# A graph network's third layer: node jobs started earlier, a ring of four chunks, the fill's mask in PSUM, ten rows of the last stage fetched ahead

## What was changed

The jobs of the third layer are put in another order: two node jobs come first, then for each chunk the next two node jobs and the chunk's edge job, and the last edge job stands alone at the end. TensorE issues three of a job's eight first-layer matmuls ahead and the other five in one piece. The gathered conical rows get a ring of four chunks in the same memory. The mask of `fill` is no longer written by ScalarE to SBUF (896 columns) but by VectorE to PSUM, 12 features (336 columns) wide, and the scan is cut into three by it. At the end of the third layer GpSimd waits for the stores and gathers ten of the 28 rows of the last stage's first chunk. In the last stage the first chunk is centered ahead of its one-hot rows of edge types, and their second part comes behind the norm.

```diff
+def by_blocks(mask):
+
+
+    wide = mask.shape[1]
+
+    def blocks(n):
+        for lo in range(0, n, wide):
+            hi = min(n, lo + wide)
+            yield slice(lo, hi), flat(mask[:, 0:hi - lo])
+
+    return blocks
+
+
+def mask_in(bank):
+
+
+    n = (512 - P - F) // C
+    return bank[:, P + F:P + F + n * C].rearrange("p (f t) -> p f t", t=C)
+
+
+def set_mask(nc, mask, flags, c):
+
+    nc.vector.tensor_copy(mask, bc_tile(flags[:, part(c)], mask.shape[1]))
...
 AHEAD = 5
+AHEAD_LAST = 10
 
 
 def ring_of(g, w):
 
     return g.ring[:, 0:2 * C * XW].rearrange("p (a k) -> p a k", a=2)[:, :, 0:C * w].rearrange("p a (t f) -> p a t f", f=w)
+
+
+SLOTS = 4
+
+
+def narrow_ring(g):
+
+    return g.ring[:, 0:SLOTS * C * CON].rearrange("p (a t f) -> p a t f", a=SLOTS, f=CON)
 
 
...
-            gather_rows(pool, g.T2, ring_of(g, CON)[:, 1], g.posI, 1, g.rows["f"][1], hi=AHEAD)
+            gather_rows(pool, g.T2, narrow_ring(g)[:, 1], g.posI, 1, g.rows["f"][1], hi=AHEAD)
...
-        ring, gm = ring_of(g, CON), sb("con_by_feature", [P, CON, C])
+        ring, gm = narrow_ring(g), sb("con_by_feature", [P, CON, C])
...
-        more, ends = sb("mask_after", [P, F, C]), sb("ends", [P, F, C])
+        ends = sb("ends", [P, F, C])
...
+        more = mask_in(pm)
...
-        jobs = [job for c in range(EC) for job in (("n", 2 * c), ("n", 2 * c + 1), ("e", c))]
+        filled, all_turned, rowed, back = (S(x) for x in ("filled", "all_turned", "rowed", "back"))
+        jobs = [("n", 0), ("n", 1)]
+        for c in range(EC):
+            jobs += [("n", 2 * c + 2), ("n", 2 * c + 3)] if c + 1 < EC else []
+            jobs += [("e", c)]
...
-                if c > 1:
-                    pool.wait_ge(ring_free, c - 1)
-                gather_rows(pool, g.T2, ring[:, c % 2], g.posI, c, rows[c % 2], lo=AHEAD if c == 1 else 0,
+                if c >= SLOTS:
+                    pool.wait_ge(ring_free, c - SLOTS + 1)
+                gather_rows(pool, g.T2, ring[:, c % SLOTS], g.posI, c, rows[c % SLOTS], lo=AHEAD if c == 1 else 0,
                             hi=C - NEAR if c in UNITS else C)
+            pool.wait_ge(ring_free, EC)
+            for b in range(2):
+                pool.wait_ge(n_stored[b], 32 * (NC // 2))
+            pool.wait_ge(e_stored, 16 * EC)
+            gather_rows(pool, g.T3, ring_of(g, F)[:, 0], g.posI, 0, g.rows["g"][0], hi=AHEAD_LAST)
 
...
-            def first(j):
-                (kind, k), b = jobs[j], j % 2
+            def total_of(j):
+                b = j % 2
                 dve.wait_ge(here[b], landed(j))
                 nc.vector.tensor_reduce(flat(total), sums[:, b].rearrange("p r t w -> p (t w) r"), AX.X, ALU.add)
                 dve.drain()
+
+            def combine(j):
...
+            def first(j):
+                total_of(j)
+                combine(j)
+
...
-                dve.wait_ge(rows[c % 2], GAT * (c // 2 + 1) - 16 * NEAR * len([k for k in UNITS if k <= c and k % 2 == c % 2]))
+                near = len([k for k in UNITS if k <= c and k % SLOTS == c % SLOTS])
+                dve.wait_ge(rows[c % SLOTS], GAT * (c // SLOTS + 1) - 16 * NEAR * near)
...
-                dve.wait_ge(more_set, c + 1)
+                set_mask(nc, more, g.more0, c)
                 dve.wait_ge(e_stored, 16 * (c + 1))
                 dve.drain()
-                fill_back(nc, dve, more[:], g.by_feature(c), ends[:])
+                for fs, m in by_blocks(more)(F):
+                    nc.vector.tensor_tensor_scan(flat(g.by_feature(c)[:, fs])[:, ::-1], m[:, ::-1], flat(ends[:, fs])[:, ::-1],
+                                                 0.0, ALU.mult, ALU.add)
                 dve.drain().then_inc(filled, 1)
 
-            first(0)
-            first(1)
-            for c in range(EC):
-                j = 3 * c
-                late = c + 1 == EC
-                if late:
-                    second(j)
-                    fill(c - 1)
-                    second(j + 1)
+            def carried_sums(c):
                 own_sums(c)
                 cr.chain(dve, c, g.preall[0:CON, c, :])
                 cr.arrive(dve, c)
                 sum_with_carry(nc, dve, g, cr.pc, run[:], c, own[:])
-                if not late:
-                    second(j)
+
+            first(0)
+            first(1)
+            second(0)
+            first(2)
+            second(1)
+            first(3)
+            for c in range(EC - 1):
+                j = 3 * c + 2
+                nodes = j + 3 < J - 1
+                carried_sums(c)
+                second(j)
                 first(j + 2)
-                if not late:
+                if nodes:
                     first(j + 3)
-                    second(j + 1)
-                    if c:
-                        fill(c - 1)
+                second(j + 1)
+                if c:
+                    fill(c - 1)
+                if nodes:
                     first(j + 4)
                 second(j + 2)
                 dve.drain()
+            total_of(J - 1)
+            fill(EC - 2)
+            carried_sums(EC - 1)
+            combine(J - 1)
+            second(J - 1)
+            dve.drain()
             fill(EC - 1)
             nc.vector.memset(frow[:, EC * P:], 0.0)
...
-            def mask_after(c):
-                if c:
-                    act.wait_ge(filled, c)
-                nc.scalar.copy(more[:], bc_tile(g.more0[:, part(c)], F)).then_inc(more_set, 1)
+            def copy_mask(c):
+                if c:
+                    act.wait_ge(cr.owned, c)
+                nc.scalar.copy(mask[:], bc_tile(g.same0[:, part(c)], CON)).then_inc(masked, 1)
 
             for j in range(2):
                 load(j)
-            for c in range(EC):
-                j = 3 * c
-                if c:
-                    act.wait_ge(cr.owned, c)
-                nc.scalar.copy(mask[:], bc_tile(g.same0[:, part(c)], CON)).then_inc(masked, 1)
-                hidden(j, range(2 if c else 0, 8))
+            copy_mask(0)
+            hidden(0, range(8))
+            hidden(1, range(2))
+            out(0)
+            hidden(1, range(2, 8))
+            hidden(2, range(2))
+            out(1)
+            for c in range(EC - 1):
+                j = 3 * c + 2
+                if c:
+                    copy_mask(c)
+                hidden(j, range(2, 8))
                 hidden(j + 1, range(2))
                 out(j)
                 hidden(j + 1, range(2, 8))
-                if c + 1 < EC:
-                    hidden(j + 2, range(2))
+                hidden(j + 2, range(2))
                 out(j + 1)
-                if c + 1 == EC:
-                    mask_after(c)
-                hidden(j + 2, range(2 if c + 1 < EC else 0, 8))
-                if j + 3 < J:
+                hidden(j + 2, range(2, 8))
+                if c + 2 < EC:
                     hidden(j + 3, range(2))
+                else:
+                    copy_mask(EC - 1)
                 out(j + 2)
-                if c + 1 < EC:
-                    mask_after(c)
+            hidden(J - 1, range(8))
+            out(J - 1)
...
-                hidden(j, range(2, 6))
+                hidden(j, range(3, 8))
                 if j:
                     pe.wait_ge(out_sb, j)
                 out(j, 0)
-                hidden(j, range(6, 8))
                 if carry is not None:
                     cr.turn(pe, carry, run[:, :, C - 1])
                 if more:
-                    hidden(j + 1, range(2))
+                    hidden(j + 1, range(3))
                 out(j, 1).then_inc(out_done, 1)
                 if carry is not None:
                     cr.turn_back(pe, carry)
 
-            hidden(0, range(2))
-            for c in range(EC):
-                j = 3 * c
-                if c + 1 < EC:
-                    step(j, carry=c)
-                    step(j + 1)
-                else:
-                    step(j)
-                    step(j + 1, more=False)
-                    cr.turn(pe, c, run[:, :, C - 1])
-                    cr.turn_back(pe, c)
-                    hidden(j + 2, range(2))
-                step(j + 2, more=j + 3 < J)
+            hidden(0, range(3))
+            step(0)
+            step(1)
+            for c in range(EC - 1):
+                j = 3 * c + 2
+                step(j, carry=c)
+                step(j + 1)
+                step(j + 2, more=c + 2 < EC)
+            cr.turn(pe, EC - 1, run[:, :, C - 1])
+            cr.turn_back(pe, EC - 1)
+            hidden(J - 1, range(3))
+            step(J - 1, more=False)
...
-        rows, scattered = [SW("rows0"), SW("rows1")], [SW("scattered0"), SW("scattered1")]
+        rows, scattered = g.rows["g"], [SW("scattered0"), SW("scattered1")]
...
-                gather_rows(pool, g.T3, ring[:, c % 2], g.posI, c, rows[c % 2])
+                gather_rows(pool, g.T3, ring[:, c % 2], g.posI, c, rows[c % 2], lo=0 if c else AHEAD_LAST)
...
+            ns = center(0)
             one_hot(0, 0)
```

(36 more changed lines are left out.)

## The program it belongs to

```python
# third layer, h = relu(layernorm(x))
radial, conical = h[:, :16], h[:, 16:]
rows, cols = concat([i, j]), concat([j, i])          # every edge both ways
neighbor_sum = segment_sum(conical[cols], rows, N)
deg = clip(segment_sum(ones, rows, N), 1)[:, None]
x = x + relu(concat([radial, neighbor_sum / deg]) @ W1 + b1) @ W2 + b2

# fourth layer, h = relu(layernorm(x)), x_src = h[src], y_dst = h[dst]
msg = einsum("eb,ebo->eo", w_comp[etype], einsum("ei,bio->ebo", x_src, weight))
a = tanh(relu(sum((x_src @ A1_w.T + A1_b) * (y_dst @ A2_w.T + A2_b + rel_emb[etype]), -1) / sqrt(32)))
nei = segment_sum(a[:, None] * msg, dst, N)          # then a self loop, a ReLU, and x is added
```

## The kernel as it stood

| What | Value |
|---|---|
| median of 3 runs | 4531.26 us (4530.95 to 4535.24) |
| the profiled execution's own time | 4521.31 us |
| its span | 4519.6 us |
| mean granted clock of TensorE | 0.691 |
| VectorE busy, whole span | 2981.2 us (66%) |
| GpSimd busy, whole span | 3346.6 us (74%) |
| TensorE busy, whole span | 2330.4 us (52%) |
| ScalarE busy, whole span | 955.7 us (21%) |
| first and last VectorE instruction of the third layer start at | 2957.10 us and 3462.61 us |
| first matmul result of the last stage used by VectorE at | 3517.34 us |
| VectorE busy in 3050 to 3350 us | 80.76, 82.43 and 82.28 us of each 100 |

### Profiler output for the unedited kernel

How to read it: one execution, slowest core, us unless ns; L and a number is a source line. 1 busy time by engine, 2 the same in 40 slices (tenths; PEclk the granted TensorE clock), 3 DMA queues, 4 the chain that set the end, 5 groups by cost and what they waited for, 6 DMA issues and landing times. The chain is left out here.

```text
span 4519.6 us, 38613 instructions
## 1 busy us (share of the span) xinstructions
PE 2330.4 (52%) x9656; PEld 1491.6 (33%) x9656; DVE 2981.2 (66%) x3975; ACT 955.7 (21%) x1485; POOL 3346.6 (74%) x3131
## 2 busy tenths in 40 slices
PE   6740167766777830000533332068883676767663
PEld 6730144444555520000533332023221443434431
DVE  9986477776888846666311111068884899999995
ACT  0002122212555521111000000045552111111110
POOL 7777777774777757776688888877773777777776
PEclk9975555555899965555555555589996877777776
DMA  1025444442444432222122222255552111111110
GB/s 31 14 67 158 102 97 101 97 96 70 163 164 161 149 100 70 68 68 67 15 6 6 6 6 6 5 162 174 179 181 74 30 27 32 30 28 29 30 30 9
DMA packets 353504, 328.33 MB, mean 73 GB/s; under 512 B 228075, under 2 KB 300342, under 8 KB 352076
## 3 DMA queue, kind: packets, MB, share of 16 engines
q1 hardware_dynamic: 84640, 230.35, 14.3%
q0 software_dynamic: 143616, 45.45, 10.7%
q10 hardware_dynamic: 125024, 50.06, 4.9%
HBM read 170.38 MB, written 156.58 MB: 72 GB/s over the span
## 5 line engine op out<-in xcount | busy, mean ns | idle before, releaser
L549 POOL DMA_INDIRECT ring<-x_table,pos x784 | 777.6, 992 | 347.6 <-issue 243.6
L1489 POOL DMA_INDIRECT sum_table<-e_add_rows,e_add_idx x392 | 612.7, 1563 | 119.7 <-issue 117.8
L2077 PE MATMUL g_pX<-w,g_h_T 128*128 128x512 f32 x784 | 444.1, 717 | 159.4 <-DVEq L1931 159.3
L1895 POOL DMA_INDIRECT out_x<-g_out_rows,end_index x392 | 412.7, 1053 | 122.5 <-issue 119.2
L549 POOL DMA_INDIRECT ring<-h_table,src x392 | 406.1, 1036 | 129.9 <-issue 123.9
L549 POOL DMA_INDIRECT ring<-g_table,pos x392 | 376.6, 961 | 160.7 <-issue 124.2
L549 POOL DMA_INDIRECT ring<-con_table,pos x372 | 384.0, 1032 | 144.6 <-issue 112.7
L348 POOL DMA_INDIRECT x_dst<-in_x,dst x392 | 373.3, 952 | 130.9 <-issue 130.6
L1795 PE MATMUL f_pH<-f_T,w2in 128*128 128x448 f32 x672 | 307.5, 598 | 217.8 <-DVE f_T L1662 217.8
L1544 PE MATMUL e_pS<-e_values,e_equal 128*128 128x18 f32 x784 | 169.8, 379 | 383.8 <-DVEq L1518 318.7
L168 ACT ACTIVATE norm_sq<-norm_xc 128x896 f32<-128x896 f32 x168 | 157.0, 949 | 843.9 <-DVE norm_xc L141 658.3
(11 more groups left out here) (349 smaller groups left out, 5073.2 us busy)
## 6 DMA issues: line engine op xcount, KB each, us to landing
f_sums<-sum_table ACTq DMA_DIRECT2D x126, 238.0 KB
sum_table<-c_zero SPq DMA_DIRECT2D x39, 715.0 KB
rows_near<-con_table SPq DMA_DIRECT2D x1536, 0.1 KB
g_table<-c_g SPq DMA_DIRECT2D x42, 448.0 KB, 2.7
rows_near<-con_table ACTq DMA_DIRECT2D x1024, 0.1 KB
h_table<-a_xp SPq DMA_DIRECT2D x28, 560.0 KB, 3.4
a_x<-in_x SPq DMA_DIRECT2D x28, 448.0 KB, 5.9
b_h_node<-h_table ACTq DMA_DIRECT2D x28, 448.0 KB, 5.1
```

Source lines behind the costliest of these rows:

```text
L549: pool.indirect_dma_start(out=ring[:, t, :], out_offset=None, in_=table, in_offset=bass.IndirectOffsetOnAxis(ap=idx[:, c * C + t:c * C + t ...
L1489: pool.indirect_dma_start(out=g.sums[b], out_offset=bass.IndirectOffsetOnAxis(ap=aidx[:, c % 2, t:t + 1], axis=0), in_=add[:, c % 2, t, :] ...
L1895: pool.indirect_dma_start(out=g.out, out_offset=bass.IndirectOffsetOnAxis(ap=g.endI[:, n:n + 1], axis=0), in_=out[:, c % 2, t, :], in_offs ...
L2077: last = nc.tensor.matmul(pX[d % 2][:, j * 512:(j + 1) * 512], tsb[:, 0, quad], g.w3[:, (2 * d + j) % 4, :], start=True, stop=True)
```

## Measured

New time over old: 1.0115, so slower.

The kernel became slower: 4583.36 us (median of 4 runs, 4581.93 to 4584.84) against 4532.41 us for the kernel before in the same runs, a ratio of 1.0115 (95% interval 1.0101 to 1.0129), some 51 us. The profiled execution of the changed kernel has a span of 4581.7 us at a mean granted clock of 0.687.

The account below looks back on a forecast made before the run. VectorE was taken to set the pace to the end. From 4531 us, 6 us off the third layer (15 gained, 9 for the mask) and 10 off the last stage's start gave 4515 us, range 4503 to 4527.

Parts of the forecast that it names:

- The carry's wait stays.: Third layer, VectorE ahead of the own sums: the 30.9 us wait for TensorE's carry stays, matmuls still standing between the transposes.
- Starting the node jobs earlier saves 15 us of waiting for ScalarE.: Third layer, VectorE ahead of the transposes back: earlier node jobs remove 15 of 17.0 us of waiting for ScalarE.
- The mask costs 9 us.: Third layer's fill: VectorE's mask copy and the scan cut in three add 0.65 us a chunk, 9 us over 14.
- Four chunks of ring bring nothing by themselves.: Third layer, GpSimd's gathers: the ring of two chunks stalls nobody, so four chunks gain nothing by themselves.
- About 10 us arrive at the last stage.: Start of last stage: ten rows fetched earlier save 12.6 us, less perhaps 1 us showing and a 1.28 us one-hot step.
- a risk of 5 us: End of third layer: the prefetch might hold up the stage's end, so that only 5 us of its gain arrive.
- The worst case that the prediction allowed for: Whole kernel, 4549 us: mask costs 2 us a chunk (28 us), TensorE's order saves only 5, prefetch brings 5.

## Review

### Why the prediction was wrong

Forecast was a gain of 16 us, 6 in the third layer and 10 at the start of the last stage; measured was a loss of 51 us. The main cause is TensorE's new order: it issues three first-layer matmuls of the next job, instead of two, between the two transposes that carry the running sum from chunk to chunk, and VectorE waits for the second transpose; the second half of a job's output stands behind the same three. With nothing but two in place of three the changed kernel fell from 4583.36 to 4555.96 us, and the kernel before with nothing but the new order rose from 4530.21 to 4560.62 us: 27 and 30 us, a good half of the loss. The second cause is the new order of the jobs: the two ends of the layer take 112.7 to 117.6 us in all five kernels that have it and 97.6 to 98.2 us in the three that have not; it was not run by itself. The third is the fill's mask: put alone into the kernel before it cost 13 us, and with TensorE's order put back, taking the mask off VectorE as well gave 7 us, with intervals that overlap. The ten rows ahead gave 1.4 us back in the trace and 6 us by the times.

- **"The carry's wait stays."** This is the step that failed. It was read as a fixed price because matmuls stand between the transposes before and after; how many, and at which clock they run, was not asked. VectorE's wait ahead of the own sums went from 33.1 to 63.7 us. A third matmul came in, and as it no longer ran ahead of the turn (the first transpose), TensorE was done earlier: it sat idle for 66.3 us ahead of the 14 turns instead of 28.0. In a chunk of the middle its matmuls between the transposes ran at a granted clock of 0.52 instead of 1.00 and took 4.70 us instead of 1.72. The Trainium skill, on the page "TensorE: Matmul & The Clock Gate", in the section "Loop structure matters more than you think", says that the loop nest decides whether matmuls stay at the fast clock, and that a long wait for a DMA between matmuls makes TensorE go cold. The traces agree for a wait for VectorE: with idle times near 2.1 us ahead of the turn most turns took 0.28 us, and with 4.2 us or more most took 0.38 us. Idle time alone does not decide: with TensorE's order put back a turn behind 3.60 us took 0.28 us and one behind 3.24 us took 0.39 us, and in the kernel before the wait for the carry was 2.1 us in 10 of 13 chunks and 3.8 us in three whose idle times were hardly longer. Two parts of the change lengthened the idle time: the third matmul (66.3 us with it, 54.0 with two) and the mask on VectorE (28.0 to 42.7 us when put alone into the kernel before); 13 us more stand at the first and the last turn, where the order of the jobs is another.
- **"Starting the node jobs earlier saves 15 us of waiting for ScalarE."** This failed too. The waits ahead of the outputs' transposes doubled instead, from 32.4 to 63.1 us over the layer. About half of the growth is TensorE's order again: from the first to the thirteenth carried sum these waits went from 14.3 to 28.4 us, and with two matmuls ahead they were 16.1. There VectorE's order of work is the same before and after but for the mask; two node jobs were only moved from the layer's end to its start. The other half is at the ends, where they went from 17.0 to 33.7 us. At the start the outputs of these two jobs stood alone: 8.65 and 6.34 us of waiting. At the end 7.06 us took the place of 3.44 and 1.20. With both TensorE's order and the mask put back, a chunk took 34.3 us, as before (34.0), and the layer was still 21.5 us longer, some 18 us of it at the ends.
- **"The mask costs 9 us."** Its instructions do: 14 copies of 0.500 us, 7.0 us, and 1.4 us for the cut scan (14 times 2.12 less 2.02). The copy was forecast at 0.35 to 0.45 us from a copy inside SBUF that takes 0.384 us for 448 columns; 336 columns to PSUM take longer than those. The Trainium skill's page "VectorE: DVE Perf Modes", section "Why PSUM operands drop a tier", has fp32 operations with an operand in PSUM at the single rate; 1.49 ns a column here against 0.86 in SBUF agrees, though a copy inside SBUF that swaps the layout also takes 0.53 us for 448 columns, and the mask's source repeats 28 columns, so that the layout may have a part in it. Missed was what the longer work does to TensorE: put alone into the kernel before, the mask raised the wait for the carry from 33.1 to 45.2 us and the time by 13 us.
- **"Four chunks of ring bring nothing by themselves."** This held as far as the trace shows: GpSimd's gathers of conical rows have 110.1 us of idle time in both kernels, the same to the tenth. The ring was not run alone.
- **"About 10 us arrive at the last stage."** The ten rows ran while VectorE ended the layer, and showed 1.1 us, as forecast. But GpSimd began the next stage 8.3 us after the last of them, where it took 0.9 us behind VectorE before. That the end of a stage could be held up had been seen as a risk of 5 us. The first rows were in use 1.4 us earlier than with the ten rows left out, in the trace. The time without them was 6 us longer; of the other 5 us, 3.3 are a slower clock in the last stage's first matmuls, which other kernels with the ten rows had too, and the rest is not explained.

The worst case that the prediction allowed for, 4549 us, also missed: it had a dear mask and a late prefetch, and saw in TensorE's order at worst a smaller gain.

### What to carry to other kernels

Before more work is put between two steps that another engine waits for, read what stands between them now and at which granted clock it runs; a wait "for TensorE" is a sum of matmuls, and here the same two took 1.72 us at the full clock and 3.24 us at the lower one, behind a longer idle time. Work that is finished earlier on one engine can leave it idle where the chain passes through it: one matmul less ahead of the turn was 11 to 12 us more idle time over the 14 turns. Moving jobs from the end of a stage to its start cost 15 to 20 us here, since nothing else stood beside them at the start; price the start as well as the end.

### What the runs showed that was not expected

- The end of a stage is held up by GpSimd gathers that were issued last: 8.3 us behind ten of them in all four kernels that gather them, 5.6 us where five conical rows are gathered at the end of the stage ahead of the third layer (in both kernels), and 0.30 us on VectorE with the ten rows left out. That their landing is what is waited for would fit, and was not tested by itself.
- In the middle of the layer, in all kernels with two matmuls between the transposes, the carry's wait lies near 2.1 us, or from 3.3 to 4.5 us; the stretches whose clock was read were at 1.00 with a wait of 2.14 us and at 0.50 with 4.44 us. In the kernel before 3 of the 14 took 3.8 us. A change of 0.60 us in VectorE's work a chunk was enough to bring six more chunks from the one to the other.
